# Second biases per tile, a barrier without SyncE's stores, shorter runs of low loads, and twenty unread TensorE products in a four-layer transformer kernel

## The chip, the cores and the metric

One Trainium2 (trn2) chip, one of its cores. The metric is the device time in microseconds of one execution of the program. Five engines work side by side, each with its own instruction stream, and order each other by semaphores: TensorE (PE in the profile; PEld is its weight load), VectorE (DVE), ScalarE (ACT), GpSimd (POOL) and SyncE (SP). Transfers issued by SP go through one queue (q1 in the profile), those issued by POOL through another (q0).

## What the kernel computes

The input is `x`, 2 sequences of 1024 rows of 256 numbers. Four gated blocks are added to it in turn: cross-attention, a quantised feed-forward layer, a second attention layer, and a mixture of experts. The last is what most of the change is about:

```python
gate_scores = jax.nn.softmax(x @ Wg + bg, axis=-1)
topk_scores, topk_idx = jax.lax.top_k(gate_scores, TOP_K)          # 2 of 8
topk_scores = topk_scores / (jnp.sum(topk_scores, axis=-1, keepdims=True) + 1e-08)
onehot = jax.nn.one_hot(topk_idx, NUM_EXPERTS, dtype=x.dtype)
combine_w = jnp.einsum('bsk,bske->bse', topk_scores, onehot)
for e in range(NUM_EXPERTS):
    h = jax.nn.gelu(x @ W1[e] + b1[e])
    y = h @ W2[e] + b2[e]                                          # b2[e]: the second bias
    output = output + y * combine_w[..., e:e + 1]
x = x + jnp.tanh(g_ffn[1]) * output
```

## The kernel before

**Three earlier blocks, then one barrier.** The first three blocks run as one long software pipeline over 16 row tiles of 128 rows (two sequences of 8 tiles, in groups of 4). The order on every engine is written out by hand. In the last part of it the second sequence (`y = B - 1`) goes through the tail of the attention block in two groups `g`: norm, attention, norm, feed-forward, norm, add to the stream, norm. Each norm needs an inverse root, made on POOL by `d_rsqrt(y, g, n)` (n counts the norms, 0 to 3): DVE makes the moments, POOL takes the root, DVE goes on in `norm_end` or `d_norm4`. `d_fed_forward` adds the feed-forward product, which PE makes in `d_second`, to the rows.

**Expert weights.** Each expert's weights are held as a bf16 high part and a bf16 low part, in 4 blocks of 1024 columns each (`EBLK`), 32 blocks in all. POOL loads the high part (`load_high`), ACT writes its negative where the low part belongs (`negate`), and POOL loads the same numbers again in adding mode (`load_low`; 256 KB each), which leaves the rounding rest. Blocks 0 to 10 are loaded low beside the first sequence's tail, 11 to 19 in one run between the norms of the second sequence's tail, 20 to 27 after its last root. The last expert's four blocks (28 to 31) lie where that stage still works, so they are loaded behind the barrier.

**The barrier (`stage_end`).** Each of the five engines drains, counts up `stage_done` and waits until all five have. SP first waits until its four stores of the split rows have landed (`d_stored`). POOL waits without a drain, after its low loads.

**Routing.** Behind the barrier DVE finds the two experts of every row, counts, and sorts the rows by expert into 39 tiles (`TILES`) of 128 rows with one expert each. PE helps with prefix sums and with a product of one-hot tiles (L2203) that yields the row numbers. PE also transposes `combine` (L2187), ACT copies it (L1142), and PE multiplies it with the second biases (`second_biases`, L2193): the result, the weighted second bias of all rows, is added to the stream `res` by DVE (L1728) and stored by SP into `sum_rows`, onto which the tiles are later added.

**The tile loop.** For tile j, POOL gathers the rows (`gather`, L763), PE transposes them (`tile_in`, L2220), DVE copies them (`take_xT`, L1681), PE multiplies with the first weights (`first_chunk`, L2236), ACT adds the first bias and applies gelu (`hidden`, L1151), DVE splits into two bf16 parts (`split_hidden`, L1698 and L1700), PE multiplies with the second weights (`second_chunk`, L2244 and L2246) two tiles later, DVE weights the result (`take_y`, L1710 and L1712), and POOL adds it to the rows in memory (`scatter`, L772). PE does the first product of tile j and the second of tile j - 2 in one turn (`products`). The first six tiles are written out, then loops run over six tiles a pass, and the last three are written out again. Engines read a tile's expert number into a register with `value_load`: PE once for a pass (from `packed`, L2226), ACT once for a tile (from `tile_expert`, L1157).

**Before the first tile** PE waits for the biases (`r_b2_in`) and for all low loads (`low_in`), transposes tiles 0 and 1, waits for `packed` and starts `products`.

## Time and profile before

| | |
|---|---|
| median of 3 runs | 719.4 us (718.76 to 720.94) |
| profiled execution | 720.6 us, its span 718.9 us (1.7 us lie outside the span) |
| PE busy | 563.7 us, 78% of the span |
| DVE busy | 451.2 us, 63% |
| ACT busy | 309.9 us, 43% |
| POOL busy | 263.5 us, 37% |
| mean granted TensorE clock | 0.846 of full speed |

How to read the rows below. A timeline row gives the start in us from the span's start, the duration in us, the engine, the line, the operation, what it writes and reads, and how many instructions of one kind were merged (x4: four, from the first start to the last end). In square brackets stands the time in which the engine was idle before it, and the instruction that ended that wait. An engine's name with a q is its sequencer (ACTq, PEldq, SPq). A windows row gives the stretch, its length, then for PE, PEld, DVE, ACT and POOL the busy time and the number of instructions, then the granted TensorE clock (1.00 is 2.4 GHz, 0.50 is 1.2 GHz), the mean busy share of the DMA engines, and GB/s. A source row gives the shortest, median and longest duration in ns, and the first and last start.

### The profile page before, as it was taken

Reading aid. Unit: us, or ns where it says so; the run is one execution under the profiler, and the core shown is the slowest. Engines: PE = TensorE matmul, PEld = TensorE weight load, DVE = VectorE, ACT = ScalarE, POOL = GpSimd, SP = SyncE. Lnnn points to the kernel's source line nnn. Section 1 sums busy time; section 2 is a strip of 40 time slices with the busy share of each in tenths; the row PEclk is TensorE's granted clock in tenths of the full one; section 3 lists DMA queues with packets and bytes.
Section 4 is the critical chain, followed back from the end, with each engine's and each line's share of the span. In section 5 each row is a group of like instructions: output and inputs, shape, how many; then the busy total and the mean of one; then the engine's idle time right before and its main releaser. Section 6 shows DMA issues by size and latency. Waiting matters only on the chain.

```text
span 718.9 us, 13701 instructions
## 1 busy us (share of the span) xinstructions
PE 563.7 (78%) x4135; PEld 399.1 (56%) x4136; DVE 451.2 (63%) x1194; ACT 309.9 (43%) x645; POOL 263.5 (37%) x275
## 2 busy tenths in 40 slices
PE   4867784698599688998847145789999999999990
PEld 3755143253366455575625143577777777877760
DVE  4698599644676398268696838636555656555550
ACT  2666685275743233335544413034434343434330
POOL 2252533110310146006357273214544454565421
PEclk9879557588799979999859555589999999999996
DMA  8600800000000029806987889802232322222324
GB/s 269 219 1 1 117 1 0 1 0 1 0 1 1 0 33 195 125 1 64 155 120 100 89 136 118 190 17 47 46 46 45 44 44 44 44 44 44 44 31 131
DMA packets 48019, 46.99 MB, mean 65 GB/s; under 512 B 6022, under 2 KB 42090, under 8 KB 47947
## 3 DMA queue, kind: packets, MB, share of 16 engines
q0 software_dynamic: 33216, 31.36, 32.5%
q1 hardware_dynamic: 14763, 15.12, 6.7%
q8 instruction: 22, 0.36, 0.2%
q14 instruction: 18, 0.15, 0.1%
HBM read 49.66 MB, written 11.47 MB: 85 GB/s over the span
## 4 chain that ended last, share of the span: by engine, by line
PE 56%; DVE 20%; ACT 7%; issue 4%; DVEq 4%; DMA 3%; POOL 2%; ACTq 1%; SPq 0%; POOLq 0%
PE ps L2236 15%; PE ps L1770 13%; PE ps L2244 9%; PE ps L2246 5%; PE ps L2021 3%; DVE stats L1172 2%; DVE EWS L1324 2%; PE ps L1957 2%; DVE EWS L1326 2%; DVE EWS L1315 1%; POOL EWS L608 1%; DVE acc L1412 1%; PE ps L2220 1%; DMA split_rows<-EWS 1%; PE ps L1953 1%
## 5 line engine op out<-in xcount | busy, mean ns | idle before, releaser
L2236 PE MATMUL ps<-xT,EWS 128*128 128x128 bf16 x1872 | 159.2, 223 | 5.6 <-DVE xT L1681 4.3
L2236 PEld LDWEIGHTS ps<-xT,EWS 128*128 x1872 | 132.5, 99 | 43.1 <-issue 8.0
L1151 ACT ACTIVATE hid<-ps,expert_b 128x128 f32<-128x128 f32 x312 | 84.6, 382 | 109.7 <-PE ps L2236 109.6
L2244 PE MATMUL ps<-EWS,hid 128*128 x312 | 118.5, 382 | 2.0 <-DVE hid L1700 1.6
L772 POOL DMA_INDIRECT sum_rows<-rows_out,dst_now x39 | 69.9, 1794 | 113.6 <-DVE src_now L1691 79.8
L2246 PE MATMUL ps<-EWS,hid 128*128 x312 | 85.5, 274 | 0.0
L1681 DVE COPY xT<-ps 128x512 bf16<-128x512 bf16 x39 | 16.5, 423 | 78.3 <-PE ps L2220 78.3
L594 POOL TENSOR_SCALAR rstd<-moments 128x4 f32<-128x4 f32 x28 | 11.6, 413 | 119.3 <-DVEq L1176 119.0
L763 POOL DMA_INDIRECT rows_in<-split_rows,src_now x39 | 41.3, 1058 | 33.2 <-DVE src_now L1691 22.6
L1700 DVE TENSOR_TENSOR hid<-hid 128x1024 bf16<-128x1024 f32 x39 | 48.0, 1230 | 3.9 <-issue 1.4
L649 POOL TENSOR_SCALAR EWS<-EWS 128x1024 bf16<-128x1024 f32 x16 | 17.5, 1095 | 83.6 <-ACT EWS L939 75.9
L1770 PE MATMUL ps<-VP,EWS 128*128 128x333 f32 x144 | 44.2, 451 | 2.8 <-ACT EWS L1000 2.8
L608 POOL DMA_DIRECT2D EWS<-in_L_ffn_W_dram x32 | 36.0, 2466 | 11.9 <-ACT EWS L799 11.7
L2021 PE MATMUL ps<-EWS 128*128 128x512 f32 (+3 forms) x96 | 36.4, 519 | 1.1 <-ACT VP L987 1.1
L1698 DVE CAST hid<-hid 128x1024 bf16<-128x1024 f32 x39 | 27.0, 693 | 15.2 <-ACT hid L1151 15.2
L2244 PEld LDWEIGHTS ps<-EWS,hid 128*128 128x128 bf16 x312 | 30.4, 97 | 6.8 <-issue 3.3
L1770 PEld LDWEIGHTS ps<-VP,EWS 128*128 128x128 f32 x144 | 26.3, 192 | 13.5 <-ACT EWS L1000 3.3
L799 ACT ACTIVATE EWS<-EWS 128x1024 bf16<-128x1024 bf16 x32 | 31.4, 1042 | 1.7 <-DMA EWS<-in_L_ffn_W_dram 1.5
L596 POOL TENSOR_TENSOR rstd<-rstd,minus_half 128x4 f32<-128x4 f32 x28 | 31.1, 1111 | 2.3
L2246 PEld LDWEIGHTS ps<-EWS,hid 128*128 128x128 bf16 x312 | 30.7, 98 | 0.2
L2050 PE MATMUL ps<-ident,acc 128*128 128x128 f32 x64 | 11.0, 332 | 24.4 <-DVEq L1471 15.0
L1172 DVE BATCH_NORM_STATS2 stats<-res 128x6 f32<-128x256 f32 x64 | 22.5, 414 | 10.9 <-DMA res<-in_x_dram 9.9
(275 smaller groups left out, 1120.6 us busy)
## 6 DMA issues: line engine op xcount, KB each, us to landing
EWS<-in_L_ffn_W_dram POOLq DMA_DIRECT2D x64, 256.0 KB, 9.1
res<-in_x_dram SPq DMA_DIRECT2D x4, 512.0 KB, 7.9
res<-EWS POOLq DMA_DIRECT2D x4, 512.0 KB, 9.7
acc<-f2b_s POOLq DMA_DIRECT2D x4, 512.0 KB, 8.0
split_rows<-EWS SPq DMA_DIRECT2D x4, 512.0 KB, 9.0
sum_rows<-res SPq DMA_DIRECT2D x4, 512.0 KB, 4.4
EWS<-in_L_ffn_w_dram SPq DMA_DIRECT2D x1, 1024.0 KB, 9.1
stage_in<-in_L_ffn_w_dram SPq DMA_DIRECT2D x1, 1024.0 KB, 11.2
```

What stands on the lines that cost most here:

```text
L608: pool.dma_start(out=block_parts(ORDER[n], k)[1], in_=block_source(ORDER[n], k), accum_op=ALU.add).then_inc(low_in, 16)
L763: pool.indirect_dma_start(out=rows_in[:, u, :], out_offset=None, in_=split_rows, in_offset=bass.IndirectOffsetOnAxis(ap=src_now[:, u:u + 1 ...
L772: pool.indirect_dma_start(out=sum_rows, out_offset=bass.IndirectOffsetOnAxis(ap=dst_now[:, u:u + 1], axis=0), in_=rows_out[:, u, :], in_of ...
L799: act.activation(low, high, ACT.Copy, scale=-1.0).then_inc(block_negated, 1)
L1151: last = act.activation(hid[:, v, m * P:(m + 1) * P], bank(2 + 2 * v + m // 4)[:, (m % 4) * P:(m % 4 + 1) * P], ACT.Gelu_apprx_tanh, bias= ...
L1172: dve.bn_stats(stats[:, j, :], tile_of(j))
L1700: dve.tensor_tensor(lo, hid[:, v, :], hi, ALU.subtract).then_inc(m_hid16, 1)
L1770: last = pe.matmul(dst, lhsT(c), rhs(c), start=(c == 0), stop=(c == n - 1))
L2021: last = pe.matmul(bank(h)[:, 0:n], QmT[:, c, i * P:(i + 1) * P], nT[:, c, h * 512:h * 512 + n], start=(c == 0), stop=(c == DC - 1 and h ! ...
L2236: last = pe.matmul(dst, lhsT, rhs, start=(n == 0), stop=(n == len(terms) - 1))
L2244: pe.matmul(at, hid16[:, v, 0, m, :], expert_w2_at(EWS, e, m, 2, DC, H, D), start=(m == 0), stop=False)
L2246: return pe.matmul(at[:, 0:D], hid16[:, v, 1, m, :], expert_w2_at(EWS, e, m, 1, DC, H, D), start=False, stop=(m == HC - 1))
```

## The change

Five edits.

1. **Second biases per tile.** The product of `combine` with the second biases is gone, with PE's 16 transposes, ACT's copies, PE's 16 products, DVE's 8 additions to `res`, and the semaphores between them. Instead SP loads the second biases of all experts once, spread over all partitions (1 MB written), into `stage_in` early in the program, as soon as its earlier user is through. In `take_y` DVE now reads the tile's expert number, writes weight times second bias into `rows_out`, and adds both halves of the product to it: three operations where there were two, and the wait for the product stands behind the first of them.
2. **The barrier.** SP no longer waits for its stores ahead of it. POOL waits for them behind it instead, directly ahead of the last expert's `load_high`. The stream is stored into `sum_rows` by SP as soon as it is final (`store_base`, for both sequences), ahead of the barrier, not behind it.
3. **Runs of low loads.** Blocks 11 to 25 are loaded in runs of 4, 4, 3 and 4 between the roots of the second sequence's tail; two are left for behind the last root. Before, nine stood in one run ahead of the third norm's roots, and eight behind the last.
4. **Unread work ahead of the tiles.** PE multiplies 20 times a 128x128 by a 128x512 bf16 operand into a bank that nobody reads, between the routing product and the first `tile_in`. ACT applies one gelu to one column that nobody reads, after its last `negate`.
5. **PE's wait** for all low loads stands behind the transposes of tiles 0 and 1, not ahead of them.

```diff
@@ sync
-            sp.dma_start(e2b_s[:], e2b).then_inc(in_late, 16)
...
+            sp.wait_ge(su_tern, 2)
+            vec(stage_in[:].rearrange("p a n -> p (a n)"), e2b.rearrange("e d -> (e d)"), in_b2)
...
+            def store_base(b, g):
+                sp.wait_ge(d_n4, GB * b + g + 1)
+                t = TB * b + G * g
+                sp.dma_start(sum_tiles[:, t:t + G, :], res[:, t:t + G, :]).then_inc(base_stored, 16)
             for b in range(B):
                 for g in range(GB):
                     store_split(b, g)
-            sp.wait_ge(d_stored, 16 * GB * B)
+                for g in range(GB):
+                    store_base(b, g)
             stage_end(sp, END_3)
...
-            for n in range(NT // 4):
-                sp.wait_ge(r_b2_in, n + 1)
-                sp.dma_start(sum_tiles[:, 4 * n:4 * n + 4, :], res[:, 4 * n:4 * n + 4, :]).then_inc(base_stored, 16)
@@ gpsimd
                         add_bias(y, 1)
-                        load_low(11, EARLY * EBLK)
+                        load_low(11, 15)
+                        d_rsqrt(y, 0, 2)
+                        load_low(15, 19)
+                        d_rsqrt(y, 1, 2)
+                        load_low(19, 22)
+                        d_rsqrt(y, 0, 3)
+                        load_low(22, 26)
+                        d_rsqrt(y, 1, 3)
...
-            load_low(EARLY * EBLK, EARLY * EBLK + LATE)
+            load_low(26, EARLY * EBLK + LATE)
...
+            pool.wait_ge(d_stored, 16 * GB * B)
             load_high(E - 1)
             load_low((E - 1) * EBLK, E * EBLK)
@@ scalar
-            act.wait_ge(r_cT_psum, 1)
-            for n in range(NT // 4):
-                last = act.activation(combineT[:, 4 * n:4 * n + 4, :].rearrange("e t p -> e (t p)"),
-                                      ps[0:E, 4 + n, :], ACT.Copy)
-            last.then_inc(r_cT, 1)
             negate((E - 1) * EBLK, E * EBLK)
+            act.activation(unread[:], zero_col[:], ACT.Gelu_apprx_tanh)
@@ vector, take_y
-                dve.wait_ge(m_y_psum, j[0] + 1)
+                e = dve.value_load(tile_expert[0:1, bass.ds(j[0], 1)], min_val=0, max_val=E - 1)
                 if stored is not None:
                     dve.wait_ge(m_out[u], 16 * stored)
                 dve.tensor_copy(dst_now[:, u:u + 1], dst_row[:, bass.ds(j[0], 1)])
                 y, w = bank(1 + 6 * (j[1] % 2)), row_weight[:, j[1] % WR:j[1] % WR + 1]
-                dve.tensor_scalar(rows_out[:, u, :], y[:, 0:D], w, None, ALU.mult)
-                dve.drain()
-                dve.scalar_tensor_tensor(rows_out[:, u, :], y[:, D:2 * D], w, rows_out[:, u, :], ALU.mult, ALU.add
-                                         ).then_inc(m_y, 1)
+                dve.tensor_scalar(rows_out[:, u, :], second_bias[:, bass.ds(e, 1), :].rearrange("p o d -> p (o d)"),
+                                  w, None, ALU.mult)
+                dve.drain()
+                dve.wait_ge(m_y_psum, j[0] + 1)
+                for part in range(2):
+                    last = dve.scalar_tensor_tensor(rows_out[:, u, :], y[:, part * D:(part + 1) * D], w,
+                                                    rows_out[:, u, :], ALU.mult, ALU.add)
+                    if part == 0:
+                        dve.drain()
+                last.then_inc(m_y, 1)
@@ vector, ahead of the tiles
-            for n in range(NT // 4):
-                dve.wait_ge(r_b2, n + 1)
-                for h in range(2):
-                    t = 4 * n + 2 * h
-                    r = res[:, t:t + 2, :].rearrange("p j d -> p (j d)")
-                    last = dve.tensor_tensor(r, bank(B2_BANKS[n] + h), r, ALU.add)
-                last.then_inc(r_b2_in, 1)
@@ tensor
-            pe.wait_ge(r_combine, 1)
-            for t in range(NT):
-                last = pe.transpose(ps[0:E, 4 + t // 4, (t % 4) * P:(t % 4 + 1) * P], combine[:, t, :], ident[:])
-            last.then_inc(r_cT_psum, 1)
...
-            second_biases(0)
-            second_biases(1)
             for q in range(NTK // 8):
...
-            second_biases(2)
-            pe.wait_ge(r_b2_in, 1)
-            second_biases(3)
+            pe.wait_ge(r_expert, 1)
+            pe.wait_ge(high_in[0], 16 * EBLK * len(HIGH_SETS[0]))
+            for k in range(20):
+                pe.matmul(bank(3), ident16[:], expert_w1(ORDER[0], 0)[:, 0, 0:512], start=True, stop=True)
...
             pe.wait_ge(r_expert, 1)
-            pe.wait_ge(r_b2_in, 4)
-            pe.wait_ge(low_in, 16 * EBLK * E)
             tile_in((0, 0), 0)
             tile_in((1, 1), 0)
+            pe.wait_ge(low_in, 16 * EBLK * E)
             pe.wait_ge(r_packed, 1)
```

## Rows read from the trace of the kernel before

**Rows 1.** Windows of the whole core: loop, second turn, end of low loads.

```profile
500.00:700.00 200.00, 193.25 (x2269) 150.66 (x2267) 116.31 (x299) 80.23 (x277) 94.11 (x65) 1.00 0.30 44
...
477.00:481.00 4.00, 4.00 (x30) 2.97 (x29) 1.60 (x2) 0.00 (x0) 1.92 (x1) 0.57 0.12 34
...
456.00:459.00 3.00, 3.00 (x8) 2.09 (x7) 3.00 (x7) 0.00 (x0) 2.15 (x2) 0.50 0.37 56
```

**Rows 2.** Timeline of POOL, DVE and PE around the third norm's first root.

```profile
384.70 10.68 POOL L608 DMA_DIRECT2D EWS<-in_L_ffn_W_dram  x9
395.71 1.03 POOL L596 TENSOR_TENSOR rstd<-rstd,minus_half 128x4 f32<-128x4 f32 x1
...
391.28 1.22 DVE L1445 SCALAR_TENSOR_TENSOR EWS<-EWS 128x1024 f32<-128x1024 f32 x1
396.77 1.67 DVE L1412 SCALAR_TENSOR_TENSOR acc<-acc,rstd,beta_s 128x256 f32<-128x256 f32 x4 [4.27 <-POOL rstd L596]
398.63 1.29 DVE L1452 TENSOR_TENSOR acc<-ps,acc 128x512 f32<-128x512 f32 x2 [0.19 <-issue]
...
392.56 3.72 PE L1770 MATMUL ps<-F_s,EWS 128*128 128x256 f32 x16 [2.22 <-DVE EWS L1445]
```

**Rows 3.** Timeline of DVE across the barrier.

```profile
423.86 0.19 DVE L1481 TENSOR_TENSOR logits<-ps,bg_s 128x32 f32<-128x32 f32 x1 [3.92 <-PE ps L1770]
428.72 0.28 DVE L1566 TENSOR_REDUCE gsum<-logits 128x16 f32<-128x128 f32 x1 [4.67 <-SPq L392]
```

**Rows 4.** Timeline of POOL and ACT: the last expert's high loads and negatives.

```profile
430.46 2.67 POOL L602 DMA_DIRECT2D EWS<-in_L_ffn_W_dram  x4
...
443.51 3.89 ACT L799 ACTIVATE EWS<-EWS 128x1024 bf16<-128x1024 bf16 x4 [1.52 <-DMA EWS<-in_L_ffn_W_dram]
```

**Rows 5.** Timeline of DVE, POOL and PE from row numbers to tile 2.

```profile
453.71 0.20 DVE L1664 COPY code<-ps 128x39 f32<-128x39 f32 x1 [0.84 <-PEq L2208]
461.11 1.29 DVE L1728 TENSOR_TENSOR res<-ps,res 128x512 f32<-128x512 f32 x2 [1.48 <-PE ps L2193]
...
456.35 1.13 POOL L763 DMA_INDIRECT rows_in<-split_rows,src_now  x1 [6.94 <-DVE src_now L1691]
...
465.39 5.30 PE L2236 MATMUL ps<-xT,EWS 128*128 128x128 bf16 x48 [1.88 <-DVE xT L1681]
470.78 3.33 PE L2236 MATMUL ps<-xT,EWS 128*128 128x128 bf16 x48
476.74 0.60 PE L2236 MATMUL ps<-xT,EWS 128*128 128x128 bf16 x6 [2.41 <-DVE xT L1681]
```

**Rows 6.** Source view of the gathers, L763, from 455 to 478.

```profile
DMA to landing us min/median/max: 2.7/3.5/5.6
```

**Rows 7.** Source views of the register loads: PE, then ACT.

```profile
L2226 PEldq TENSOR_LOAD <-packed x7: 302/312/1104, 463.7 to 676.7; - x7
...
L1157 ACTq TENSOR_LOAD <-tile_expert x39: 273/278/485, 443.7 to 690.2; - x39
```

**Rows 8.** Timeline of ACT in the tiles: tile 0, 2, 3, and 36.

```profile
470.80 1.28 ACT L1151 ACT_TABLE_LOAD   x1 [23.40 <-PE ps L2236]
483.89 2.17 ACT L1151 ACTIVATE hid<-ps,expert_b 128x128 f32<-128x128 f32 x8 [7.47 <-PE ps L2236]
489.39 2.17 ACT L1151 ACTIVATE hid<-ps,expert_b 128x128 f32<-128x128 f32 x8 [3.33 <-PE ps L2236]
...
683.36 2.17 ACT L1151 ACTIVATE hid<-ps,expert_b 128x128 f32<-128x128 f32 x8 [4.30 <-PE ps L2236]
```

**Rows 9.** Groups by line: table loads; busy, mean ns, idle before.

```profile
L1151 ACT ACT_TABLE_LOAD x6 | 7.7, 1283 | 47.5 <-PE ps L2236 47.5
```

**Rows 10.** Timeline of DVE and PE in one tile of the loop.

```profile
516.00 1.23 DVE L1700 TENSOR_TENSOR hid<-hid 128x1024 bf16<-128x1024 f32 x1
520.36 0.48 DVE L1712 SCALAR_TENSOR_TENSOR rows_out<-ps,row_weight,rows_out 128x256 f32<-128x256 f32 x1
...
519.11 0.61 PE L2236 MATMUL ps<-xT,EWS 128*128 128x128 bf16 x6
```

More of the change, by code:

```diff
@@ L287, in gated_blocks_kernel @@
         combine = sb5("combine", [P, NT, E])
-        combineT = sb5("combineT", [E, NT, P])
+        unread = sb5("unread", [P, 1])
         strictly_lower = sb5("strictly_lower", [P, P])
@@ L373, in gated_blocks_kernel @@
                              "r_code", "r_expert"))
-        r_shift, r_combine, r_cT_psum, r_cT, r_b2, r_b2_in = (sem(n) for n in (
-            "r_shift", "r_combine", "r_cT_psum", "r_cT", "r_b2", "r_b2_in"))
+        r_shift, r_combine = sem("r_shift"), sem("r_combine")
         r_packed = sem("r_packed")
@@ L724, in _ @@
                             add_bias(y, g)
-                    for g in range(GB):
-                        d_rsqrt(y, g, 2)
                     if not last_turn:
+                        for g in range(GB):
+                            d_rsqrt(y, g, 2)
                         load_low(0, 4)
-                    for g in range(GB):
-                        d_rsqrt(y, g, 3)
-                    if not last_turn:
+                        for g in range(GB):
+                            d_rsqrt(y, g, 3)
                         load_low(4, 11)
-            load_low(EARLY * EBLK, EARLY * EBLK + LATE)
+            load_low(26, EARLY * EBLK + LATE)
             pool.sem_inc(stage_done, 1)
@@ L1368, in _ @@
             a_inverses(TB + G, G)
-            dve.wait_ge(in_late, 16 * 8)
+            dve.wait_ge(in_late, 16 * 7)
             def c_attended(b, i):
@@ L1991, in _ @@
             second_layer(TB - 1)
-            pe.wait_ge(in_late, 16 * 8)
+            pe.wait_ge(in_late, 16 * 7)
             def c_queries(b, g):
@@ L2184, in _ @@
             pe.matmul(bank(1)[:, 0:NT * E], ones5[:], flat_count, start=True, stop=True).then_inc(r_prefix, 1)
-            pe.wait_ge(r_combine, 1)
-            for t in range(NT):
-                last = pe.transpose(ps[0:E, 4 + t // 4, (t % 4) * P:(t % 4 + 1) * P], combine[:, t, :], ident[:])
-            last.then_inc(r_cT_psum, 1)
-            pe.wait_ge(r_cT, 1)
-            def second_biases(n):
-                for j in range(4):
-                    last = pe.matmul(bank(B2_BANKS[n] + j // 2)[:, (j % 2) * D:(j % 2 + 1) * D],
-                                     combineT[:, 4 * n + j, :], e2b_s[:], start=True, stop=True)
-                last.then_inc(r_b2, 1)
-            second_biases(0)
-            second_biases(1)
             for q in range(NTK // 8):
```

7 lines of the change are left out of this document (4 added, 3 removed).

## The prediction

> **What bounds the kernel now.** I read the windows by stage first, to see which engine is full where. In the tile loop PE is busy for 193.25 of 200 us at the full clock of 2.4 GHz, DVE for 116 [rows 1]: there PE sets the pace, and only work taken from PE would pay. The change takes none from it there. Ahead of the loop no engine is full, so I followed the chain of waits through the last 75 us before the first tile, and then read the timelines of single engines around each step of that chain. Four places show. DVE stands 4.27 us for a root that POOL makes late, since nine DMA issues are ahead of it [rows 2]. DVE stands 4.67 us at the barrier for SP [rows 3]. DVE and PE are busy with the second biases, in turn, when the first rows have come (DVE's last two additions wait 1.48 us for PE) [rows 5]. And the first three tiles run slowly: 5.30 us for the 48 products of tile 0, 3.33 us for those of tile 1 [rows 5], and a clock of 0.57 in the middle of tile 2 [rows 1]. The change goes at each of the four. I sum what each is worth on the chain, in order of time, and carry the shift along.
>
> **Term 1, short runs of low loads.** POOL's nine issues take 10.68 us, 1.19 each, from 384.70 [rows 2]. With four ahead of it the root can begin at 384.7 + 4.75 = 389.5; with 1.03 us for the power and some 0.3 for the step ahead of it, it is there by 391. DVE's own work ahead of it ends at 391.28 + 1.22 = 392.5 [rows 2], so the wait of 4.27 us goes. Not all of it comes back: what is late next is PE. Its feed-forward product starts at 392.56 and takes 3.72 us, to 396.28 [rows 2]; DVE's second addition (half of 1.29) then ends at 396.9, where before it ended at 398.63 + 1.29 = 399.9 [rows 2]. That is 2.9 us (my estimate: 2.9; bounds: 4.2 if the product were no limit, 2.4 if the runs of 4, 3 and 4 that now stand ahead of the next roots each delay one by a tenth or two). I take the runs themselves at nothing: 3 to 4 issues are 3.6 to 4.8 us, and between two roots DVE has a whole norm to do; without that cover a run would cost up to its 4.8 us.
>
> **Term 2, the barrier.** DVE reaches it at 423.86 + 0.19 = 424.05 and goes on at 428.72, after 4.67 us, released by SP [rows 3]. SP no longer waits. Latest is then DVE itself: SP only issues three or four stores more, and POOL has two issues behind its last root (2.4 us), which DVE's remaining work outlasts. DVE's own drain and the semaphore leave about 0.2 us, so the term is 4.5 us. With term 1 the routing starts at 428.72 - 7.4 = 421.3. Routing on DVE has the same instructions, and PE's work taken out of it was waited for only behind it.
>
> **Term 3, the first tile.** Two things must be there when PE starts tile 0, besides its own.
>
> The rows: the first gather is issued at 456.35 [rows 5], less 7.4 is 448.95, the second some 1.4 later. From issue to landing it is 2.7 to 5.6 us, median 3.5 [rows 6]: tile 1's rows at 453.9 (453.1 to 456.0).
>
> The low loads of the last expert: POOL starts their high part at 430.46, ACT its negatives at 443.51 [rows 4], and traffic falls off by 457 (0.37 in 456 to 459 [rows 1]), so 13.05 us and then 13.5. The high part now waits for the split stores themselves. Before, these landed just ahead of the barrier, at some 428.5; if they take as long behind an earlier DVE they land at 428.5 - 2.9 = 425.6, and if the stores of the stream and the low loads that run beside them eat that up, at 428.5. So the last low load lands between 425.6 + 26.55 = 452.2 and 455.1; I take the middle, 453.6.
>
> Both say about 453.9. Then come tile 1's transposes (0.3) and PE's register load: up to 1.10 us for the first [rows 7], plus 0.3 of arithmetic. Products start at 455.5. Before, it was 465.39 [rows 5]: 9.9 us, of which 7.4 are terms 1 and 2, and 2.5 are new. The biases' work is what went (DVE's additions ended at 462.4 [rows 5]); what comes in its place is the landing of rows and low loads. Bounds: 453.1 + 0.8 = 453.9 with a short register load, 456.0 + 1.7 = 457.7, so 11.5 to 7.7 us.
>
> **Term 4, tiles 0 to 2.** The unread products begin when PE is through with the routing product, before DVE's 453.71 [rows 5], so at about 446.3. Columns cost 5.30 us for 48 products of 128 in tile 0 and 3.33 in tile 1 [rows 5]; 20 products of 512 are thus 8.8 us at the lower level and at most 5.5 at the upper. They end between 452 and 455, and so leave PE little idle time ahead of tile 0; at 8.8 they would delay tile 0's transposes by a good microsecond, which is inside the bounds above. I expect tile 0 at the upper level: 5.30 - 3.33 = 2.0 us. Tile 2's products wait for ACT's gelu of tile 0, and that for a table load of 1.28 us [rows 8]; if the unread gelu has loaded the table, 1.3 us more are saved. PE's pause ahead of tile 2, 2.41 us before [rows 5], is cut to about one, so the clock should not fall there: tile 2's turn took 483.89 - 476.74 = 7.15 us, a later one 2.17 + 3.33 = 5.50 [rows 5, 8], another 1.65. Together 4.9 us. Bounds: nothing of the clock, 1.3; nothing at all, 0.
>
> On the table load there is a rule against the change. The loop's six table loads [rows 9] are one in each pass, the first at tile 0. Behind the loop, at 683.36, tile 36 has none [rows 8], though that is code of its own: the placement knows what the loop leaves loaded. So I hold it likely that a gelu ahead of the loop makes all six superfluous. The Trainium skill, "ScalarE activation tables: per-element evaluation and per-set limits", section "Table sets in the compiler and the runtime", says that the back end places table loads per block; by that each pass keeps its own load, and the unread gelu only adds one. By that rule the sum would be 1.3 us smaller. The trace speaks against it at tile 36, and at the loop's head it shows nothing either way. The other five loads I take at nothing: DVE's split of those tiles ends before PE asks for it.
>
> **The loop and the rest, at nothing.** `take_y` gains an addition of 0.48 us [rows 10] and a drain, and a register load. The cover: the split of a tile ends at 516.00 + 1.23 = 517.2, PE asks for it at 519.11 [rows 10], 1.9 us. Of this 0.6 go to the addition, up to 0.5 to the load by ACT's rows (1.1 by PE's longest) [rows 7]; behind it on DVE wait the naming of the next rows and the split. Some 0.2 to 0.8 us of cover stay. The three stores' move, the 1 MB of spread biases early, and the first sequence's stream store fall where DMA work is not waited for. At the end DVE's last weighting is as long as before.
>
> **Sum.** 9.9 + 4.9 = 14.8 us. The profiled execution took 720.6 us: its span of 718.9 becomes 704.1, its time 705.8. It was 1.2 us above the median of the runs, so against the median the forecast is 704.6 us.
>
> **The rivals.**
> 1. The clock is not kept: PE's idle time between the unread work and tile 0, or ahead of tile 2, is enough for the lower level. For it: in 477 to 481 the granted clock was 0.57, after a pause of 2.41 us [rows 1, 5]. Against: the pauses I work out are about 1 to 2 us. Then 2.0 + 1.65 are missing: 708.2.
> 2. The per-block table loads stay: 1.3 us missing, 705.9. At the head of the loop nothing speaks against it.
> 3. The last expert's transfers become the bound, since the stores of the stream now run beside the low loads as well. If they land no earlier than before, at 457, products start at 458.6: 6.8 us in place of 9.9, and with the longer pause the clock goes too: 711.3. For it: POOL can't start before the stores have landed. Against: the low loads themselves start earlier, in shorter runs.
> 4. The slower side: DVE becomes the bound of the loop through the register load. It decides once load and wait take more than the 1.3 us of cover left by the addition; beyond that each of some 36 tiles pays the excess, and from 1.3 + 0.41 = 1.7 us a tile the whole gain is gone. At 2 us a tile: 704.6 + 25 = 730. Against: 0.27 to 0.5 us on ACT, 1.10 at most on PE [rows 7].
>
> **How the numbers follow.** The forecast with the table loads gone has 0.45, rival 2 has 0.20, rival 1 0.17, rival 3 0.10, rival 4 0.04; 0.04 is left for a gain that stays within the noise or that I don't see. Predicted: 704.6. The bounds of term 3 (1.6 better, 2.2 worse) and of the others carry the forecast and rival 2 over 702 to 708; the range takes in rival 1 and most of rival 3: 701.5 to 711. Some 0.3% (2.2 us) is what a measurement of this kernel can tell from no change. Faster by more: 0.93, within: 0.02, slower: 0.05.
>
> **What would show it.** Term 1: DVE's L1412 begins within 0.5 us of L1445's end. Term 2: the first routing instruction 0.3 us behind DVE's last of the stage, near 421. Term 3: tile 0's L2236 near 455.5, its wait ended by rows or by the low loads; if near 458.6, rival 3. Term 4: tile 0's 48 products in about 3.3 us, no table load at tile 0, a clock of 1.00 through tile 2. The loop: the same PE busy share as before. The prediction is wrong if PE waits for DVE's split in the loop, or if the routing itself gets longer because POOL's loads now run beside other parts of it.

## The result, and the profile after

The changed kernel takes 711.12 us (median of 9 runs, 707.62 to 713.64) against 719.01 us for the kernel before (9 runs on the same chip, 714.93 to 721.09). The ratio is 0.989, with a 95% interval of 0.9869 to 0.991, so the gain is 7.9 us (6.5 to 9.4 us). The forecast was 14.8 us: the sign is right, little more than half of the size came, and 711.12 lies just above the range's upper end of 711.0. The profiled execution took 713.64 us with a span of 711.9 us, against 720.6 and 718.9 us before.

First the timeline of VectorE (DVE), GpSimd (POOL) and TensorE (PE) of the changed kernel around the third norm, where [rows 2] show the kernel before. Columns are start, duration, engine, line, operation, tiles, and in brackets the idle time ahead with what ended it.

```profile
394.36 1.10 POOL L599 TENSOR_TENSOR rstd<-rstd,minus_half 128x4 f32<-128x4 f32 x1
395.42 4.45 POOL L611 DMA_DIRECT2D EWS<-in_L_ffn_W_dram  x4
...
409.84 4.48 POOL L611 DMA_DIRECT2D EWS<-in_L_ffn_W_dram  x4
...
418.48 2.66 POOL L611 DMA_DIRECT2D EWS<-in_L_ffn_W_dram  x2
...
395.67 1.22 DVE L1453 SCALAR_TENSOR_TENSOR EWS<-EWS 128x1024 f32<-128x1024 f32 x1
396.98 1.67 DVE L1420 SCALAR_TENSOR_TENSOR acc<-acc,rstd,beta_s 128x256 f32<-128x256 f32 x4
...
400.70 0.69 DVE L1460 TENSOR_TENSOR acc<-ps,acc 128x512 f32<-128x512 f32 x1 [0.97 <-PE ps L1778]
...
410.27 2.35 DVE L1188 TENSOR_SCALAR acc<-res,moments,rstd 128x256 f32<-128x256 f32 x4
...
418.54 2.21 DVE L1188 TENSOR_SCALAR acc<-res,moments,rstd 128x256 f32<-128x256 f32 x4 [1.19 <-POOL rstd L599]
...
396.94 3.72 PE L1778 MATMUL ps<-F_s,EWS 128*128 128x256 f32 x16 [2.22 <-DVE EWS L1453]
```

The root is there 0.2 us before DVE's L1453 starts, and DVE goes on at 396.98 without a wait: the 4.27 us are gone. PE is late next, as forecast: from L1453 to the end of the second addition it is now 401.39 - 395.67 = 5.72 us, where it was 399.92 - 391.28 = 8.64. But the two groups of the last normalisation, L1188, take 2.35 and 2.21 us. The kernel before has 1.38 us for both:

```profile
408.74 1.38 DVE L1180 TENSOR_SCALAR acc<-res,moments,rstd 128x256 f32<-128x256 f32 x4
...
416.03 1.38 DVE L1180 TENSOR_SCALAR acc<-res,moments,rstd 128x256 f32<-128x256 f32 x4 [1.18 <-POOL rstd L596]
```

The barrier on DVE, against [rows 3]: 0.24 us in place of 4.67.

```profile
427.20 0.19 DVE L1489 TENSOR_TENSOR logits<-ps,bg_s 128x32 f32<-128x32 f32 x1 [3.92 <-PE ps L1778]
427.63 0.29 DVE L1574 TENSOR_REDUCE gsum<-logits 128x16 f32<-128x128 f32 x1 [0.24 <-DVEq L392]
```

PE's timeline from the unread products to tile 2, against [rows 5]:

```profile
453.16 6.13 PE L2208 MATMUL ps<-EWS,ident 128*128 128x512 bf16 x20 [0.27 <-issue]
459.12 0.39 PE L2216 MATMUL ps<-ident,rows_in 128*128 128x128 bf16 x4
460.12 0.40 PE L2216 MATMUL ps<-ident,rows_in 128*128 128x128 bf16 x4 [0.61 <-DMA rows_in<-split_rows,src_now]
461.44 4.30 PE L2232 MATMUL ps<-xT,EWS 128*128 128x128 bf16 x48 [0.93 <-DVE xT L1689]
...
465.84 4.34 PE L2232 MATMUL ps<-xT,EWS 128*128 128x128 bf16 x48
...
470.57 0.60 PE L2232 MATMUL ps<-xT,EWS 128*128 128x128 bf16 x6 [0.17 <-issue]
```

The granted clock is 1.00 (2.4 GHz) in both tiles (the column behind POOL's in the windows row of tile 0 below), and yet 48 products take 4.30 and 4.34 us, not 3.33.

```profile
461.00:465.00 4.00, 3.56 (x42) 2.84 (x42) 0.11 (x2) 0.00 (x0) 0.85 (x1) 1.00 0.14 38
```

The pause ahead of tile 2 has shrunk from 2.41 to 0.17 us. ACT's groups by line from 440 us to the end (busy time and mean; idle time ahead) show one table load, at the unread gelu, and none in the loop, which had six [rows 9]:

```profile
L1159 ACT ACTIVATE hid<-ps,expert_b 128x128 f32<-128x128 f32 x312 | 84.7, 382 | 158.8 <-PE ps L2232 158.8
...
L1153 ACT ACT_TABLE_LOAD x1 | 1.3, 1283 | 0.0
```

For the account I cut the span at four instructions that each kernel has: the third norm's L1453 (L1445 before), the first routing instruction, tile 0's first product, and tile 3's. Stretches in us, from the starts of these instructions: the kernel before in four profiles (one of them the first experiment, whose only addition is issued near 54 us), the changed one in three.

| Stretch | before | changed | gain of the means | forecast |
|---|---|---|---|---|
| start to L1453 | 390.49 to 394.51 | 392.56 to 395.67 | -1.6 | 0 |
| to routing | 37.43 to 38.11 | 31.95 to 31.96 | 5.9 | 7.4 |
| to first product | 36.67 to 36.75 | 33.48 to 33.81 | 3.0 | 2.5 |
| to tile 3 | 18.30 to 18.75 | 14.84 to 14.99 | 3.6 | 4.9 |
| to the end | 233.98 to 234.74 | 235.62 to 236.42 | -1.7 | 0 |

The sum is 9.2 us, and 10.8 us without the first row; the medians' 7.9 us are a little below the one, their interval's end of 9.4 us above it.

### The profile page after: what moved, and what is told of

Its sections match the earlier page's. It is cut to its first block, busy times and chain, and to the rows that moved or that the text cites. A ratio compares the mean times of both kernels' runs of the same rounds, so it can differ in the third digit from the quotient of the medians.

```text
span 711.9 us, 13865 instructions
## 1 busy us (share of the span) xinstructions
PE 553.0 (78%) x4107; PEld 389.6 (55%) x4108; DVE 466.4 (66%) x1226; ACT 302.0 (42%) x637; POOL 283.1 (40%) x275
## 4 chain that ended last, share of the span: by engine, by line
PE 56%; DVE 19%; ACT 7%; issue 6%; DMA 4%; DVEq 4%; SPq 1%; ACTq 1%; POOL 0%; POOLq 0%
PE ps L2232 15%; PE ps L1778 15%; PE ps L2240 9%; PE ps L2242 4%; PE ps L2029 3%; DVE stats L1180 3%; DMA sum_rows<-rows_out,dst_now 2%; PE ps L1965 2%; DVE EWS L1332 2%; DVE EWS L1334 2%; DMA res<-in_x_dram 1%; DVE EWS L1323 1%; PE ps L2216 1%; PE ps L1961 1%; DVE acc L1411 1%
## 5 line engine op out<-in xcount | busy, mean ns | idle before, releaser
L2232 PEld LDWEIGHTS ps<-xT,EWS 128*128 x1872 | 130.5, 98 | 40.7 <-issue 4.1
L783 POOL DMA_INDIRECT sum_rows<-rows_out,dst_now x39 | 92.0, 2359 | 93.6 <-DVE src_now L1699 47.2
L597 POOL TENSOR_SCALAR rstd<-moments 128x4 f32<-128x4 f32 x28 | 6.8, 244 | 113.3 <-DVEq L1184 113.1
L774 POOL DMA_INDIRECT rows_in<-split_rows,src_now x39 | 38.5, 988 | 29.9 <-DVE src_now L1699 19.2
L1723 DVE SCALAR_TENSOR_TENSOR rows_out<-ps,row_weight,rows_out 128x256 f32<-128x256 f32 x78 | 37.7, 484 | 9.2 <-PE ps L2242 3.2
L1180 DVE BATCH_NORM_STATS2 stats<-res 128x6 f32<-128x256 f32 x64 | 22.5, 414 | 12.1 <-DMA res<-in_x_dram 10.8
```

Source lines behind the costliest of these rows:

```text
L774: pool.indirect_dma_start(out=rows_in[:, u, :], out_offset=None, in_=split_rows, in_offset=bass.IndirectOffsetOnAxis(ap=src_now[:, u:u + 1 ...
L783: pool.indirect_dma_start(out=sum_rows, out_offset=bass.IndirectOffsetOnAxis(ap=dst_now[:, u:u + 1], axis=0), in_=rows_out[:, u, :], in_of ...
L1180: dve.bn_stats(stats[:, j, :], tile_of(j))
L1723: last = dve.scalar_tensor_tensor(rows_out[:, u, :], y[:, part * D:(part + 1) * D], w, rows_out[:, u, :], ALU.mult, ALU.add)
L2232: last = pe.matmul(dst, lhsT, rhs, start=(n == 0), stop=(n == len(terms) - 1))
```

## The experiments

Times are compared with the kernel before, run on the same chip (its medians there: 718.8, 719.09 and 719.96 us). The changed kernel itself was not timed beside them, and each ratio is known to 1.2 to 2.7 us either way, so the difference of two variants' times is known to some 2 to 3 us (my estimate from the intervals); finer differences are read from the stretches of the profiles. In the expectations the four durations of one normalised group are added up, overlaps and all: 1.63 us is the 1.38 us of the row, 2.58 and 2.44 us the 2.35 and 2.21 us.

**Is the early spreading of the biases what makes the first part late?** In the first pair of profiles the changed kernel came 4.4 us later to the third norm (395.67 against 391.28 us). Two kernels test it: the transfer alone added to the kernel before, and the transfer moved late in the changed one.

```diff
...
+            sp.wait_ge(su_tern, 2)
+            vec(stage_in[:].rearrange("p a n -> p (a n)"), e2b.rearrange("e d -> (e d)"), in_b2)
             sp.wait_ge(in_b1_rows, 16 * 9)
```

> The kernel before, with one thing added: SyncE spreads the table of second biases over all partitions into the staging buffer (1 MB, where the changed kernel does it), and nobody reads it. Theory 1: this transfer is what puts the changed kernel's first 390 us 4.4 us behind (third norm's last big VectorE operation at 395.67 instead of 391.28 us), so this kernel takes 3 to 4 us more than the one before, some 722 us, and that operation starts 3 us or more later than 391.3. Rival: the 4.4 us are the spread of executions, in which TensorE's granted clock falls differently; then this kernel takes what the one before takes, within 1 us.

718.42 us, ratio 0.9993 (0.9975 to 1.0012): nothing in the time. In its profile the third norm does come 3.2 us later than 391.28, at 394.51 us, as Theory 1 asked; but that was the slowest of its 13 runs (723.35 us).

```diff
                 for g in range(GB):
                     store_base(b, g)
+            vec(stage_in[:].rearrange("p a n -> p (a n)"), e2b.rearrange("e d -> (e d)"), in_b2)
             stage_end(sp, END_3)
```

(The two lines that issue it near 54 us are gone.)

> The changed kernel, with the spreading of the second biases issued after the stores of split rows and residual instead of near 50 us. Theory 1 (the early transfer costs the first 390 us): 3 to 4 us less than the changed kernel, some 707.5 us. Rival (spread of executions): 711 us, unless the 1 MB now delays the last low loads or the stores, which start at about 424 to 440 us; then up to 3 us more, 714 us, seen in a later first product (461.4 us in the changed kernel).

710.42 us, ratio 0.9892 (0.9869 to 0.9915): the same as the changed kernel. Theory 1's 3 to 4 us fall from both sides. Over all 18 profiles the third norm comes between 388.3 and 395.7 us, 392.0 us in the mean of the eleven with the early transfer and 391.0 us in the mean of the seven without. So I take the first row of the table for spread; that up to a microsecond of it is the transfer's is not ruled out. In this profile the clock fell back inside tile 0 (0.50 from 458.80 to 462.00 us) in spite of the unread products, which no other kernel with them shows: its 48 products took 4.88 us, and first product to tile 3 15.40 us.

**The first two terms, alone and together.** The short runs of low loads alone:

```diff
-                        load_low(11, EARLY * EBLK)
+                        load_low(11, 15)
+                        d_rsqrt(y, 0, 2)
+                        load_low(15, 19)
+                        d_rsqrt(y, 1, 2)
+                        load_low(19, 22)
+                        d_rsqrt(y, 0, 3)
+                        load_low(22, 26)
+                        d_rsqrt(y, 1, 3)
...
-            load_low(EARLY * EBLK, EARLY * EBLK + LATE)
+            load_low(26, EARLY * EBLK + LATE)
```

> The kernel before with the short runs of low loads alone. The prediction's first term: 2.9 us less, 716.1 us. Theory 2: the four VectorE instructions that normalise a group take 2.2 to 2.4 us instead of 1.38 us where the low loads' transfers now lie beside them (two groups, 0.97 and 0.83 us in the changed kernel), so only 1.1 us is left, and the time is 718 us; those instructions show 2.2 us or more in both groups. Then the barrier's wait, which here is still for SyncE's stores (4.67 us before), takes the rest or not: the stores start from the same VectorE operations, so it should stay 4.5 us; if it grows, because the stores share their engines with low loads that now come before them, nothing is left at all (719 us).

716.08 us, ratio 0.996 (0.9944 to 0.9977). The slow groups are there with nothing else of the change; DVE's timeline:

```profile
406.73 2.34 DVE L1186 TENSOR_SCALAR acc<-res,moments,rstd 128x256 f32<-128x256 f32 x4
...
414.98 2.20 DVE L1186 TENSOR_SCALAR acc<-res,moments,rstd 128x256 f32<-128x256 f32 x4 [1.20 <-POOL rstd L596]
...
428.23 0.28 DVE L1572 TENSOR_REDUCE gsum<-logits 128x16 f32<-128x128 f32 x1 [4.40 <-SPq L392]
```

The stretch to routing is 36.05 us, 1.4 to 2.1 us less than before: more than the 1.1 us of Theory 2 and less than the 2.9 us of the prediction's term. The total of 716.1 us is the one that the prediction's term asked for, but not by that term: in this kernel the clock did not fall back in tile 2 either, and first product to tile 3 took 16.13 us, some 2.4 us less than before. The stores' wait alone:

```diff
-            sp.wait_ge(d_stored, 16 * GB * B)
             stage_end(sp, END_3)
...
+            pool.wait_ge(d_stored, 16 * GB * B)
             load_high(E - 1)
```

> The kernel before with SyncE's wait for the stores of split rows moved from ahead of the barrier to GpSimd, ahead of the last expert's loads. The prediction's second term: routing starts 4.5 us earlier, and the whole kernel with it, 714.5 us. Rival: the last expert's loads now wait for the stores at the place of the barrier, and the first product waits for the low loads as before, so that they take back part: if the first product is released by the low loads and not by TensorE's own chain, the gain is under 2.5 us (717 us).

713.18 us, ratio 0.9921 (0.9895 to 0.9946). The wait at the barrier is 0.24 us, the stretch to routing 33.01 us, and both groups of the normalisation keep their short time. Here too the clock stayed up in tile 2 (16.05 us to tile 3, again some 2.4 us less than before), so the total's 5.6 us are not the price of the wait alone: the wait is worth 4.4. Why the clock stayed up in these two kernels, whose code behind routing is that of before, stays open.

> The kernel before with the short runs of low loads and with the stores' wait moved off the barrier, so the first two terms of the prediction together and nothing else of the change. Alone they gave 2.7 and 5.6 us. Theory 2: the stretch from the third norm's last big VectorE operation to the start of routing falls from 37.4 to 32 us as in the changed kernel, and these two are nearly the whole gain, 712 us, within 1.5 us of the changed kernel; the biases per tile, the unread products and the unread gelu together give back what they bring. Rival: the stretch gains 5.4 us and the total no more than that, 713.5 us or above, and the other parts bring 2.5 us or more. The prediction's terms give 711.6 us.

(The two diffs above together.) 713.85 us, ratio 0.9927 (0.9893 to 0.9962). The stretch to routing is 31.90 us, that of the changed kernel; the clock falls back in tile 2 as before, and first product to tile 3 is 17.71 us. The rival holds: these two parts bring 5.2 us, and the other parts 2.7 us net. Beside the stores the short runs are worth 33.01 - 31.90 = 1.1 us.

**The unread products.**

```diff
-            pe.wait_ge(high_in[0], 16 * EBLK * len(HIGH_SETS[0]))
-            for k in range(20):
-                pe.matmul(bank(3), ident16[:], expert_w1(ORDER[0], 0)[:, 0, 0:512], start=True, stop=True)
```

> The changed kernel without the twenty unread products. The prediction put the clock that they bring at 3.65 us: 714.8 us. Theory 3: they bring little, since the clock rises about 3 us into tile 0 by itself (2.97 us in the kernels with one part alone), and TensorE can't start 128-column products faster than one in 83 to 88 ns at the upper clock after an idle start, against 107 ns at the lower: tile 0 costs 0.3 to 1 us more, and the first product doesn't come earlier, because it waits for tile 1's rows; 711 to 712 us.

712.22 us, ratio 0.9929 (0.9901 to 0.9956): 1.1 us above the changed kernel by the medians, some 2.8 us by the ratios, with intervals that overlap. PE's timeline from tile 0 to the start of tile 2, and DVE's ahead of that start, at a granted clock of 0.50 up to about 459 us and of 1.00 behind it:

```profile
453.85 5.30 PE L2229 MATMUL ps<-xT,EWS 128*128 128x128 bf16 x48 [0.60 <-DVE xT L1689]
...
459.37 3.23 PE L2229 MATMUL ps<-xT,EWS 128*128 128x128 bf16 x48
...
464.16 0.60 PE L2229 MATMUL ps<-xT,EWS 128*128 128x128 bf16 x6 [1.34 <-DVE xT L1689]
...
462.49 1.23 DVE L1708 TENSOR_TENSOR hid<-hid 128x1024 bf16<-128x1024 f32 x1
463.63 0.42 DVE L1689 COPY xT<-ps 128x512 bf16<-128x512 bf16 x1
```

5.30 and 3.23, 8.53 us together; in the changed kernel 4.30 and 4.34, 8.64 us. The kernel before has 8.63 us, and the two kernels with one part alone 8.66 and 8.64 us, however the clock fell. A slow tile 0 is paid back in the products of tile 1, but not in the start of tile 2: DVE copies tile 2's rows behind the split of tile 0, which ends late with tile 0, and PE stands 1.34 us for that copy. From the first product to tile 2 this kernel takes 464.16 - 453.85 = 10.31 us, the changed one 470.57 - 461.44 = 9.13 us. So the unread products are worth some 1.2 us in that stretch, nearly all of it in the turn of tile 0 (5.52 us here, 4.39 there).

**Why tile 1's products are the faster ones.** Eight more unread products are put directly ahead of tile 0's, behind all its waits:

```diff
...
+                for k in range(ahead):
+                    pe.matmul(bank(5), ident16[:], expert_w1(ORDER[0], 0)[:, 0, 0:512], start=True, stop=True)
                 for m in range(HC):
...
-            products((0, 0), e[0], None)
+            products((0, 0), e[0], None, ahead=8)
```

> The changed kernel with eight more unread products of 512 columns directly ahead of tile 0's 48 products, behind all their waits. Theory 7: at the upper clock the 48 products of a tile are held to one in 83 to 88 ns by the supply of instructions to TensorE, not by the clock or the columns; while the eight long products run (about 1.8 us), the next products queue up behind them, and tile 0's 48 then take 3.4 us or less (56 ns each as long as the queue lasts) instead of 4.07 us, so that first product to first product of tile 1 is about as long as without them plus 1.1 us. Rival: the rate is that of the weights or of the clock; the 48 products take 4.0 to 4.7 us.

One execution, 708.02 us. PE's timeline, and the windows rows of its two tiles with the clock of 1.00:

```profile
455.19 1.90 PE L2254 MATMUL ps<-EWS,ident 128*128 128x512 bf16 x8 [0.57 <-DVE xT L1689]
456.92 2.88 PE L2232 MATMUL ps<-xT,EWS 128*128 128x128 bf16 x48
...
459.94 4.28 PE L2232 MATMUL ps<-xT,EWS 128*128 128x128 bf16 x48
...
457.00:460.00 3.00, 3.00 (x54) 2.88 (x53) 0.00 (x0) 0.05 (x1) 0.00 (x0) 1.00 0.05 14
460.00:464.00 4.00, 3.95 (x49) 3.20 (x48) 2.34 (x6) 2.13 (x8) 0.94 (x1) 1.00 0.13 38
```

Tile 0's 48 now take 2.88 us, one in (2.88 - 0.22) / 47 = 57 ns; tile 1's, with nothing long ahead of them, 4.28 us, one in 86 ns. Same clock, a new weight for each product in both tiles, same columns: the rate depends on whether PE was kept back just before. That neither the clock nor the loading of weights sets the 86 ns is shown, by this one execution. That what piles up is instructions, a queue, is my reading, and "queue" below means no more than that. The starts of single products speak for it: in tile 1 of the kernel before the first 31 gaps are 55 to 57 ns, and only then begins the pattern of some 64, 60 and 124 ns that tile 0 of the changed kernel has from its start.

**The loop and the end.** The take of a tile's result as it was before; the second biases are left out of the output.

```diff
-                e = dve.value_load(tile_expert[0:1, bass.ds(j[0], 1)], min_val=0, max_val=E - 1)
+                dve.wait_ge(m_y_psum, j[0] + 1)
...
-                dve.tensor_scalar(rows_out[:, u, :], second_bias[:, bass.ds(e, 1), :].rearrange("p o d -> p (o d)"),
-                                  w, None, ALU.mult)
+                dve.tensor_scalar(rows_out[:, u, :], y[:, 0:D], w, None, ALU.mult)
...
```

> The changed kernel with the two operations of the kernel before in taking a tile's result from PSUM; the second biases are left out of the output. Theory 4: the third VectorE operation and the register load cost the loop the 0.9 us by which the stretch from tile 3 to the end is longer (235.6 to 235.8 us in the changed kernels, 234.0 to 235.0 us in those with the operations of before): the stretch is back at 234.8 us and the total 0.9 us less, 710.2 us. Rival: TensorE's own stream of instructions lies differently, and the stretch stays at 235.6 us.

706.89 us, ratio 0.9843 (0.9815 to 0.9871). The stretch from tile 3 to the end is 234.89 us, so the loss there is the biases' doing. The fall of the total, 4.2 us, is more than the 1.2 us that this stretch explains, and only there did the stretches differ by more than 0.4 us from those of the changed kernel; the rest I can't place. What in the biases costs time shows in POOL's groups by line, 500 to 680 us: the mean issue of a scatter takes 1813 ns before, 2436 ns in the changed kernel, 1915 ns here. Of the kernel before, then of the changed one:

```profile
L772 POOL DMA_INDIRECT sum_rows<-rows_out,dst_now x30 | 54.4, 1813 | 81.4 <-DVE src_now L1691 74.8 <-DMA sum_rows<-rows_out,dst_now 3.5 <-issue 3.1
```

```profile
L783 POOL DMA_INDIRECT sum_rows<-rows_out,dst_now x30 | 73.1, 2436 | 65.3 <-DVE src_now L1699 42.8 <-DMA sum_rows<-rows_out,dst_now 17.4 <-DVE rows_out L1723 2.6
```

POOL's wait for the landing of the scatter before has grown from 3.5 to 17.4 us. A turn of the changed kernel's loop on DVE, then on POOL, shows why the issue is longer:

```profile
649.34 1.04 DVE L1723 SCALAR_TENSOR_TENSOR rows_out<-ps,row_weight,rows_out 128x256 f32<-128x256 f32 x2
...
650.36 0.68 DVE L1706 CAST hid<-hid 128x1024 bf16<-128x1024 f32 x1
651.11 1.23 DVE L1708 TENSOR_TENSOR hid<-hid 128x1024 bf16<-128x1024 f32 x1
```

```profile
651.29 2.51 POOL L783 DMA_INDIRECT sum_rows<-rows_out,dst_now  x1 [1.75 <-DVE src_now L1699]
```

The result is ready at 650.4, the split (CAST, then the subtraction) follows at once, and POOL's issue begins at 651.29, when the subtraction has run for 0.18 us. It ends 1.46 us behind the subtraction's end at 652.34. That is the rule in the traces: in all 18 profiles every issue that begins while the subtraction runs ends 1.42 to 1.52 us behind it, as if it waited for it, and the others, but for those that begin while a CAST runs, take 1.55 to 1.65 us. Of 39 scatters, 9 begin while it runs in the kernel before, 36 in the changed one. So the next kernel takes the result before the transposed rows:

```diff
-                    take_xT((j + 2, q + 2))
                     take_y((j - 2, q + TURN - 2), 2 * i + (q - 2) // U)
+                    take_xT((j + 2, q + 2))
```

(Likewise ahead of the loop and behind it.)

> The changed kernel with VectorE's order in a turn changed: a tile's result is taken before the transposed rows of the tile four later, not after. Theory 6: what the loop lost is the scatter chain: a scatter is issued just when VectorE splits the next tile's hidden rows in its fast form, its issue takes 2.2 to 2.5 us instead of 1.6 us, each lands 0.8 us later, and at the end the last scatters follow one another's landing, 17.0 us from TensorE's last product to the end. With the result taken some 1.4 us earlier the scatter's issue lies ahead of the split: mean issue under 2.1 us, tail 15.5 us or less, tile 3 to the end 234.3 us, total 709.6 us. Rival: the loop's 0.9 us is the time of VectorE's own operations; the order changes nothing, 711.1 us, or xT now comes late and TensorE waits for it, over 711.5 us.

706.84 us, ratio 0.9841 (0.9803 to 0.9879). An issue now begins about when the CAST does. A turn on POOL and on DVE, then the mean issue in the view of above:

```profile
642.64 1.59 POOL L783 DMA_INDIRECT sum_rows<-rows_out,dst_now  x1 [2.27 <-DVE src_now L1699]
...
642.66 0.70 DVE L1706 CAST hid<-hid 128x1024 bf16<-128x1024 f32 x1 [0.45 <-ACT hid L1159]
643.44 1.23 DVE L1708 TENSOR_TENSOR hid<-hid 128x1024 bf16<-128x1024 f32 x1
...
L783 POOL DMA_INDIRECT sum_rows<-rows_out,dst_now x31 | 53.4, 1722 | 90.7 <-DVE src_now L1699 78.9 <-DVE rows_out L1723 11.8
```

1.72 us, and no wait for a landing; no issue begins while the subtraction runs. Tile 3 to the end is 234.89 us and PE's last product to the end 16.42 us, where three profiles of the changed kernel have 16.95 to 17.64. Theory 6 holds in kind; the tail gave 0.9 us, not the 1.5 I had asked of it. The total fell by more than this stretch explains here too (4.3 us by the medians, 3.5 us by the ratios, against 1.2 us), and again I can't place the rest.

**Two edits more.** The last normalisation of the second sequence in DVE's three-operand form:

```diff
...
+                    for j in range(G):
+                        dve.scalar_tensor_tensor(acc[:, b, g, j, :], res[:, TB * b + G * g + j, :],
+                                                 moments[:, GB + g, j, 0:1],
+                                                 rstd[:, GB + g, j:j + 1].to_broadcast([P, D]),
+                                                 ALU.subtract, ALU.mult)
...
```

> The changed kernel with the last normalisation of the last two groups written with the three-operand form of VectorE instead of the two-scalar form (same result). Theory 5: only the two-scalar form from SBUF to SBUF is slowed beside low loads that land (2.58 and 2.44 us for a group instead of 1.63 us), as the three-operand norms beside the same loads keep their 1.67 us; each group then takes 1.67 us, and routing starts 1.7 us earlier: 709.4 us. Rival: any VectorE operation at this place is slowed; each group stays above 2.2 us, and the time is 711.1 us.

710.36 us, ratio 0.99 (0.9872 to 0.9928), which alone tells nothing from the changed kernel. The rows do (DVE's timeline):

```profile
406.80 1.67 DVE L1482 SCALAR_TENSOR_TENSOR acc<-res,moments,rstd 128x256 f32<-128x256 f32 x4
...
414.39 1.67 DVE L1482 SCALAR_TENSOR_TENSOR acc<-res,moments,rstd 128x256 f32<-128x256 f32 x4 [1.19 <-POOL rstd L599]
```

1.67 us each, and 30.75 us to routing in place of 31.96. Then tile 1's transposes inside tile 0's products, with sixteen unread products:

```diff
             tile_in((0, 0), 0)
-            tile_in((1, 1), 0)
             pe.wait_ge(low_in, 16 * EBLK * E)
...
-            products((0, 0), e[0], None)
+            products((0, 0), e[0], None, between=lambda: tile_in((1, 1), 0))
```

> The changed kernel with tile 1's transposes put into the middle of tile 0's products, and sixteen unread products instead of twenty. Theory 8: tile 0's first product waits only for the second tile's gathered rows, transposes and copy; with them moved, routing to first product falls from 33.7 to 32.5 us, and the total by 1.2 us to 709.9 us. Rival: the low loads of the last expert end last; then nothing changes.

709.24 us, ratio 0.9852 (0.9819 to 0.9886). Routing to first product is 32.10 us, 1.5 us less, where 1.2 us were expected; in the profiled run the tail was 18.48 us, for which I have no reason.

> The changed kernel with three edits together: the three-operand form of the last normalisation, the result taken before the transposed rows, and tile 1's transposes inside tile 0's products. If each brings what the theories say (1.2 to 1.7, 1.5 and 1.2 us) and they add, 706.8 us. If the theories of the loop and of the first tile fall, 710.4 us.

(The three edits above together.) 708.03 us (706.42 to 708.55, 5 runs), ratio 0.9837 (0.9803 to 0.9871): faster than the kernel before, and probably than the changed one, whose interval begins at 0.9869. It misses the 706.8 us of three gains that add. Its stretches are 30.75, 32.44, 14.86 and 234.71 us, 3.5 us less than the changed kernel's first profile; the total fell by 3.1 us. It is not told apart from the kernel with the result taken first.

**Was the profile of before a long one?** Both kernels again, unchanged.

> The kernel before, profiled once more. Theory 9: the stretch from first product to tile 3 differs by how the granted clock falls (16.05 to 18.75 us in five kernels with the same code there), and the 18.75 us on which the fourth term of the prediction rests was a long one: some 16 to 17.5 us here. Rival: it is 18.3 us or more whenever the rest of the kernel is as before, because the later start of tile 0 goes with it.

> As the run ahead of it, a further profile of the kernel before: Theory 9 says 16 to 17.5 us from first product to tile 3 in at least one of the two; the rival 18.3 us or more in both.

721.11 and 719.86 us, and 18.56 and 18.30 us from first product to tile 3. Theory 9 falls here and its rival holds: in the kernel before, the clock falls back in tile 2 in all four profiles, and PE's pause ahead of that tile is there again. PE's timeline of the first of the two:

```profile
466.57 5.16 PE L2236 MATMUL ps<-xT,EWS 128*128 128x128 bf16 x48 [1.88 <-DVE xT L1681]
...
471.79 3.48 PE L2236 MATMUL ps<-xT,EWS 128*128 128x128 bf16 x48
...
477.79 0.72 PE L2236 MATMUL ps<-xT,EWS 128*128 128x128 bf16 x6 [2.29 <-DVE xT L1681]
```

> The changed kernel, profiled once more. Theory 9: the first 390 us differ by several us from run to run whatever the kernel (388.3 to 395.7 us in the profiles so far), the stretches behind them repeat: 32.0 to 32.7, 33.6 to 33.8, 14.8 to 15.4 and 235.6 to 236.0 us. Rival: the changed kernel's first part is always the later one, 394 us or more.

> As the run ahead of it, a further profile of the changed kernel, with the same expectations.

711.56 and 710.96 us; the first part ends at 392.94 and 392.56 us, inside the spread of the kernel before, and the stretches between it and tile 3 lie within 0.4 us of the first profile's. Here Theory 9 has it right, and its rival falls; only the last stretch (236.42 and 236.20 us) lies 0.2 to 0.4 us above what was expected.

## Why the prediction was wrong

**Term 1 is the first step that was mis-sized.** "I take the runs themselves at nothing." At its own place it brought 8.64 - 5.72 = 2.9 us, to the tenth. But it also spread the low loads over the whole norm, and two normalisations that lay clear of their transfers came to lie beside them: (2.35 - 1.38) + (2.21 - 1.38) = 1.8 us. The net 1.1 us is what the pair with the stores' wait shows too. I asked of the runs only whether they delay a root, not what DVE does meanwhile. The three-operand form is not slowed at that place. The Trainium skill, "SBUF — State Buffer", section "Who interferes with whom", says that DVE's two-port forms, `tensor_scalar` among them, and GpSimd lock each other out of a shared pair of ports. The slowed form and the one that isn't agree with that. One row doesn't: in the kernel before, the group at 416.03 ran beside issues that began at 415.95 and took its 1.38 us, when no packet of POOL's queue was in flight. So an issue beside the group is not enough to slow it; whether the landing alone would do stays open.

**Term 2 was right:** 4.67 to 0.24 us, 4.4 for 4.5.

**Term 3 was nearly right.** Behind routing it brought 3.0 for 2.5 us. The last low load landed at 455.04, with the first product at 461.44: rival 3 is out, and tile 1's rows, transposes and copy end the wait, which moving tile 1's out of the way confirmed.

**Term 4 is the second mis-sized step.** "I expect tile 0 at the upper level: 5.30 - 3.33 = 2.0 us." The clock was at the upper level in all three profiles, so rival 1 is out for the changed kernel (in the variant with the late transfer the clock did fall inside tile 0), and the turn of tile 0 fell by 0.8 us in the mean (5.06 to 5.39 before, 4.39 to 4.51 after). The 3.33 us of [rows 5] is not the price of 48 products at that level: it is what tile 1 takes right behind a slow tile 0. From a standing start the price is 4.3 to 4.4 us, and the products of tiles 0 and 1 together stay at 8.6 to 8.7 us; what tile 0 gains reaches tile 2 all the same, by way of DVE's split. The other two pieces came: tile 1's turn fell from 6.0 to 4.73 us with the table load (1.3 for 1.3), tile 2's from 7.3 to 5.7 us with the clock (1.6 for 1.65), though tiles 3 to 5 give back 0.4 us of that (17.40 to 17.79 us), as in the two kernels with the code of before whose clock stayed up (17.83 and 17.87 us): by my reading the queue again. Rival 2 is out. The Trainium skill's "ScalarE activation tables: per-element evaluation and per-set limits", section "Table sets in the compiler and the runtime", has loads placed per block; here one ahead of the loop made all six in it go, so each pass does not keep its own.

**The loop at nothing is the third.** It lost 1.7 us. PE didn't wait for the split, as I had worked out, and DVE's register load is 0.31 us in the median and 0.63 us at most, so rival 4 is out too. What I didn't follow is POOL: the result now comes right at the split, the scatter's issue waits for the subtraction, and the scatters, each waiting for the one before to land, run late. Behind PE's last product the changed kernel takes 16.95 to 17.64 us, the one before 16.28 to 17.02 us: 0.6 us in the means. With the order changed 1.2 of the 1.7 us come back (236.08 in the mean to 234.89); 0.4 of the rest are those of tiles 3 to 5.

In sum: 14.8 - 1.8 (normalisations) + 0.5 (first tile) - 1.3 (fourth term) - 1.7 (loop) is 10.5 us, against 10.8 by the table. From there to the medians' 7.9 us lie 1.6 us in the first part, which varies by seven, and what profiled and timed executions differ by.

## What to carry to other kernels

A duration taken from a trace as "this work at that clock" must come from a place where the engine was in the same state beforehand: 48 products took 2.9, 3.3, 4.3 or 5.3 us here, and the two fastest came right after PE had been held up or slow. When transfers are spread out so that a wait goes, list what every other engine does in the stretch into which they are spread. And an operation added to an engine with slack also shifts its later operations against those of its neighbours: look at what starts on its result, and which operation is then running that it must wait for.

## What the runs showed of the hardware

- 128-column products with a new weight each come at one in 86 to 89 ns at a granted clock of 1.00 from a standing start, and at one in 56 to 57 ns, for up to 44 products on end, right behind products at the lower clock or eight of 512 columns. The Trainium skill, "TensorE: Matmul & The Clock Gate", section "Wait — 56ns, not 53.3ns?", gives 55.6 ns for back-to-back products of that width; the runs here keep to it only there.
- DVE's two-scalar form went from 1.38 to 2.35 and 2.21 us beside low loads, the three-operand form stayed at 1.67 us.
- An indirect scatter's issue on GpSimd takes 1.55 us with nothing beside it. One that begins while DVE's subtraction of the hidden rows runs ends 1.42 to 1.52 us behind that subtraction, and so takes up to 2.63 us.
